# Four layers of a graph network: the first projection and its node scores as one product on TensorE and ScalarE beside the lookup of the block bounds

## The edit

The first linear layer leaves the list of generic linear layers. The two weight matrices and two columns blocks of four (each head's weights times `att_src` or `att_dst`, summed) are joined by VectorE into one right-hand side of 264 columns. During the 25 chunks of the bounds lookup TensorE transposes two groups of `X` and multiplies two groups a chunk, and ScalarE copies both out. The table is written in three parts; the message gathers wait for these three and for the first indices, which are copied before the masks are made. SyncE loads only two weight matrices and two rows before the step tables, the other 23 behind the ends of the steps.

```diff
+        proj_xT = flat[:, 0:4 * P].rearrange("p (k j c) -> p k j c", k=2, j=2)
+        proj_w = flat[:, 4 * P:6 * P + 2 * H]
+        proj_tmp = flat[:, 6 * P + 2 * H:7 * P + 2 * H]
...
 @block.sync
-            for n, w in enumerate(("gatT", "skipT", "WlT", "WrT")):
-                sp.dma_start(wts[:, n, :], A[w]).then_inc(s_in, 16)
...
+            for n, w in enumerate(("gatT", "skipT")):
+                sp.dma_start(wts[:, n, :], A[w]).then_inc(s_first, 16)
+            for n, b in enumerate(("att_src", "att_dst")):
+                sp.dma_start(rows[:, 1 + n, :], A[b].rearrange("h c -> (h c)").partition_broadcast(P)).then_inc(s_first, 16)
             sp.wait_ge(s_tab, 1)
...
             sp.wait_ge(s_ends, 16)
+            for n, w in enumerate(("WlT", "WrT")):
+                sp.dma_start(wts[:, 2 + n, :], A[w]).then_inc(s_in, 16)
...
+            for a, b in ((0, 24), (24, 40), (40, G)):
+                sp.wait_ge(s_pout, b)
+                sp.dma_start(tab_proj[a * P:b * P].rearrange("(g p) f -> p g f", p=P), TA[:, a:b, :]).then_inc(s_ptab, 16)
             sp.wait_ge(s_chains, 1)
             sp.dma_start(end_rows, ends.unsqueeze(0)).then_inc(s_ends, 16)
...
-            write_table(1, tab_proj, TA)
...
 @block.gpsimd
-            pool.wait_ge(s_tabw, 16)
+            pool.wait_ge(s_ptab, 48)
             pool.wait_ge(s_gidx, CHUNK)
...
 @block.tensor
-            tile_transposes(2 * CH, 2 * CH + WCH)
+            pe.wait_ge(s_x, 32)
+            pe.wait_ge(s_xpad, 1)
+            pe.wait_ge(s_wcat, 1)
+
+            def turn_rows(c):
+                if c >= 2:
+                    pe.wait_ge(s_ptc, c - 1)
+                for g in range(2 * c, min(2 * c + 2, G)):
+                    mm = nc.tensor.transpose(PS[:, c % 2, g % 2 * P:(g % 2 + 1) * P], X[:, g, :], ident[:])
+                mm.then_inc(s_ptr, 1)
+
+            def project_rows(c):
+                pe.wait_ge(s_ptc, c + 1)
+                for g in range(2 * c, min(2 * c + 2, G)):
+                    if g >= 2:
+                        pe.wait_ge(s_pout, g - 1)
+                    nc.tensor.matmul(PS[:, 6 + g % 2, 0:2 * P + 2 * H], proj_xT[:, c % 2, g % 2, :], proj_w, start=True, stop=True).then_inc(s_proj, 1)
+            for c in range(WCH + 1):
+                if c < WCH:
+                    tile_transposes(2 * CH + c, 2 * CH + c + 1)
+                    turn_rows(c)
+                if c:
+                    project_rows(c - 1)
             pe.wait_ge(s_in, 16 * NW)
...
-            linear(0)
...
 @block.scalar
-            linear(0)
+            def store_rows_turned(c):
+                act.wait_ge(s_ptr, c + 1)
+                if c >= 2:
+                    act.wait_ge(s_proj, 2 * c - 2)
+                n = min(2, G - 2 * c)
+                nc.scalar.copy(proj_xT[:, c % 2, 0:n, :].rearrange("p j c -> p (j c)"), PS[:, c % 2, 0:n * P]).then_inc(s_ptc, 1)
+
+            def store_projection(g):
+                act.wait_ge(s_proj, g + 1)
+                y = PS[:, 6 + g % 2, 0:2 * P + 2 * H]
+                nc.scalar.copy(TB[:, g, :], y[:, P + 2 * H:]).then_inc(s_pact, 1)
+                nc.scalar.copy(node_ad[:, g, 0:H], y[:, P + H:P + 2 * H]).then_inc(s_pact, 1)
+                nc.scalar.copy(TA[:, g, :], y[:, 0:XW]).then_inc(s_pact, 1)
+                act.wait_ge(s_pact, 3 * g + 3)
+                act.sem_inc(s_pout, 1)
+            act.wait_ge(s_pad, 16)
+            for c in range(WCH + 1):
+                if c < WCH:
+                    store_rows_turned(c)
+                if c:
+                    for g in range(2 * c - 2, min(2 * c, G)):
+                        store_projection(g)
...
 @block.vector
+            dve.wait_ge(s_first, 64)
+            link(v.tensor_copy(proj_w[:, 0:P], wts[:, 0, :]))
+            link(v.tensor_copy(proj_w[:, P + 2 * H:], wts[:, 1, :]))
+            for n, at in ((1, P), (2, P + H)):
+                link(v.tensor_tensor(proj_tmp, wts[:, 0, :], rows[:, n, :], ALU.mult))
+                link(v.tensor_reduce(proj_w[:, at:at + H], proj_tmp.rearrange("p (h c) -> p h c", h=H), AX.X, ALU.add))
+            dve.sem_inc(s_wcat, 1)
             link(v.memset(window_i[:, WCH * P:WALL], FAR))
             tile_stream(2 * CH, WCH, window_keys,
...
             dve.sem_inc(s_chains, 1)
+            v.tensor_copy(idx[:], srcs[:, 0:UNROLL]).then_inc(s_gidx, CHUNK)
             dve.wait_ge(s_x, 32)
             dve.wait_ge(s_in, 16 * NW)
-            linear()
+            dve.wait_ge(s_pout, G)
+            link(v.tensor_copy(node_ad[:, :, H:2 * H], TA[:, :, P:XW]))
             dve.wait_ge(s_ends, 32)
...
             dve.wait_ge(s_ends, 48)
-            for n, a in ((1, H), (2, 0)):
-                link(v.tensor_tensor(ACC[:, :, 0:P], TA[:, :, 0:P], row(n), ALU.mult))
-                link(v.tensor_reduce(node_ad[:, :, a:a + H], ACC[:, :, 0:P].rearrange("p g (h c) -> p g h c", h=H), AX.X, ALU.add))
-            link(v.tensor_copy(TA[:, :, P:XW], node_ad[:, :, H:2 * H]))
-            dve.sem_inc(s_tabr, 1)
-            v.tensor_copy(idx[:], srcs[:, 0:UNROLL]).then_inc(s_gidx, CHUNK)
```

More of the change, by code:

```diff
@@ L313, in __init__ @@
                 self.idx = [sem(f"{name}_indices_landed{i}") for i in range(UNROLL // QUARTER)]
-                self.got = [sem(f"{name}_gathered{i}") for i in range(RING)]
+                self.got = s_got
                 self.d = sem(f"{name}_onehot_ready")
@@ L317, in __init__ @@
                 self.done = sem(f"{name}_step_done")
+        s_got = [sem(f"rows_gathered{i}") for i in range(RING)]
         fall = Pass("fallback")
-        s_got = [sem(f"rows_gathered{i}") for i in range(16)]
         s_gidx = sem("gat_indices_ready")
@@ L369, in gnn @@
         s_fb16 = sem("gate_bias_ready")
+        s_first = sem("projection_weights_landed")
+        s_wcat = sem("projection_weights_joined")
+        s_ptr = sem("projection_inputs_turned")
+        s_ptc = sem("projection_turns_stored")
+        s_proj = sem("projection_ready")
+        s_pout = sem("projection_stored")
+        s_pact = sem("projection_parts_stored")
+        s_ptab = sem("projection_table_written")
         block = ctx.enter_context(nc.Block())
-        NW = 15 + 12
+        NW = 13 + 10
         x_in = A["x"]
@@ L504, in _ @@
             sp.wait_ge(s_ends, 16)
+            for n, w in enumerate(("WlT", "WrT")):
+                sp.dma_start(wts[:, 2 + n, :], A[w]).then_inc(s_in, 16)
+            sp.dma_start(wts[:, 4, 0:HID], A["L2_W1"]).then_inc(s_in, 16)
+            sp.dma_start(wts[0:HID, 5, :], A["L2_W2"]).then_inc(s_in, 16)
+            sp.dma_start(wts[:, 6, :], A["L3_W1"][0:P]).then_inc(s_in, 16)
+            sp.dma_start(wts[:, 7, :], A["L3_W1"][P:2 * P]).then_inc(s_in, 16)
+            sp.dma_start(wts[:, 8, :], A["L3_W2"]).then_inc(s_in, 16)
+            sp.dma_start(wts[:, 9, :], A["L3_Wg"][0:P]).then_inc(s_in, 16)
+            sp.dma_start(wts[:, 10, :], A["L3_Wt"][0:P]).then_inc(s_in, 16)
+            sp.dma_start(wts[:, 11, :], A["L3_Wg"][P:2 * P]).then_inc(s_in, 16)
+            sp.dma_start(wts[:, 12, :], A["L3_Wt"][P:2 * P]).then_inc(s_in, 16)
+            for h in range(2):
+                sp.dma_start(wts[h * DE:(h + 1) * DE, 13, :], A["L3_W1"][2 * P:2 * P + DE]).then_inc(s_in, 16)
+            for n, b in ((0, "L0_bias"), (3, "L1_b"), (4, "L2_b1"), (5, "L2_b2"), (6, "L3_b1"), (7, "L3_b2"),
+                         (8, "L3_bg"), (9, "L3_bt"), (10, "gamma"), (11, "beta")):
+                sp.dma_start(rows[:, n, 0:A[b].shape[0]], A[b].partition_broadcast(P)).then_inc(s_in, 16)
+            for a, b in ((0, 24), (24, 40), (40, G)):
+                sp.wait_ge(s_pout, b)
+                sp.dma_start(tab_proj[a * P:b * P].rearrange("(g p) f -> p g f", p=P), TA[:, a:b, :]).then_inc(s_ptab, 16)
             sp.wait_ge(s_chains, 1)
@@ L586, in _ @@
             for d, (tab, view) in enumerate(((tab_x, X[:, :, :]), (tab_y1, Y), (tab_y2, Y))):
-                write_table(2 + d, tab, view)
-                sp.wait_ge(s_tabw, 16 * (2 + d))
+                write_table(1 + d, tab, view)
+                sp.wait_ge(s_tabw, 16 * (1 + d))
                 if d == 0:
@@ L591, in _ @@
                 choose(sp, d, lambda: dense(d), lambda: refresh_all(fall, d))
-            write_table(5, tab_ps, TA[:, :, 0:P])
-            sp.wait_ge(s_tabw, 16 * 5)
+            write_table(4, tab_ps, TA[:, :, 0:P])
+            sp.wait_ge(s_tabw, 16 * 4)
             base_regs = [sp.alloc_register(f"base{k}") for k in range(16)]
@@ L623, in _ @@
             for k in range(LIN):
-                sp.wait_ge(s_tabr, 6 + k)
+                sp.wait_ge(s_tabr, 5 + k)
                 a, b = k * LIN, min((k + 1) * LIN, FULL)
@@ L699, in _ @@
             for d, (tab, w) in enumerate(((tab_x, P), (tab_y1, HID), (tab_y2, HID))):
-                pool.wait_ge(s_tabw, 16 * (2 + d))
-                choose(pool, d, lambda: pool.sem_inc(s_slot, 1), lambda: gathers(fall, d, tab, w, 2 + d))
-            pool.wait_ge(s_tabw, 16 * 5)
```

(20 more changed lines are left out.)

## What the kernel has to compute

```python
x_proj = (x @ W_gat.T).reshape(N, H, C)              # H = 4, C = 32
a_src = jnp.einsum('nhc,hc->nh', x_proj, att_src)
a_dst = jnp.einsum('nhc,hc->nh', x_proj, att_dst)
e = a_src[src] + a_dst[dst]
e = jnp.where(e > 0, e, NEG_SLOPE * e)
alpha = _segment_softmax(e, dst, N)
agg = jax.ops.segment_sum(alpha[:, :, None] * x_proj[src], dst, num_segments=N)
out = agg.reshape(N, OUT) + bias + x @ W_skip.T
x = _layernorm(x + jax.nn.elu(out), axis=-1)
```

## Where the time went without the edit

| what | before |
|---|---|
| time, median of 3 runs | 6082.98 us (6076.09 to 6088.81) |
| the profiled execution's own time | 6070.85 us |
| its span | 6069.0 us |
| TensorE, VectorE, ScalarE, GpSimd busy | 71%, 55%, 29%, 55% |
| mean granted TensorE clock | 0.714 |
| granted clock from 50 to 200 us, 210 to 350 us | 1.00, 0.50 |
| first step-start gather, first bounds gather that waits for VectorE | 22.7 us, 86.0 us |
| 7 rounds of `linear(0)` | 98 products of 415 ns, 49 transposes of 294 ns |
| first row gather of the message loop | 262.5 us |

### Its profile

How to read it: one execution, slowest core, us unless ns; L and a number is a source line. 1 busy time by engine, 2 the same in 40 slices (tenths; PEclk the granted TensorE clock), 3 DMA queues, 4 the chain that set the end, 5 groups by cost and what they waited for, 6 DMA issues and landing times.

```text
span 6069.0 us, 125277 instructions
## 1 busy us (share of the span) xinstructions
PE 4312.6 (71%) x29972; PEld 3578.2 (59%) x29973; DVE 3333.4 (55%) x9639; ACT 1765.2 (29%) x4590; POOL 3308.8 (55%) x3402
## 2 busy tenths in 40 slices
PE   1278888888888888269947773777777777777773
PEld 0256666666666666158847673556666656666653
DVE  6578888888888888820141116344443444444446
ACT  0122222222222222000020001555555555555543
POOL 4277777777777777000000001777777777777740
PEclk9655555555555555589969896888888888888877
DMA  3244444444444444155409881444444444444420
GB/s 93 55 111 121 120 117 121 116 120 120 117 121 118 117 121 118 26 181 201 159 0 376 341 332 38 105 105 104 105 104 105 106 105 104 104 105 106 106 57 22
DMA packets 551487, 743.92 MB, mean 123 GB/s; under 512 B 326990, under 2 KB 421750, under 8 KB 532455
## 3 DMA queue, kind: packets, MB, share of 16 engines
q1 hardware_dynamic: 442761, 516.06, 26.6%
q0 software_dynamic: 108512, 225.86, 16.1%
HBM read 640.04 MB, written 101.48 MB: 122 GB/s over the span
## 4 chain that ended last, share of the span: by engine, by line
POOL 34%; PE 25%; issue 19%; DVE 12%; DMA 5%; DVEq 2%; ACT 2%; POOLq 1%; SPq 1%; ACTq 0%
POOL work L713 25%; PE PS L936 10%; POOL work L692 8%; PE PS L918 7%; DMA region<-adj 3%; PE PS L873 3%; PE PS L848 2%; DVE ACC L1474 2%; DMA work<-tab_proj,idx 1%; PE PS L1022 1%; POOL work L657 1%; PE PS L842 1%; DVE region L1415 1%; DVEq L758 1%; PE PS L885 1%
## 5 line engine op out<-in xcount | busy, mean ns | idle before, releaser
L713 POOL DMA_INDIRECT work<-tab_ps,idx x1664 | 1583.8, 952 | 1843.8 <-DMA tab_ps<-region 1336.9
L692 POOL DMA_INDIRECT work<-tab_proj,idx x1664 | 1659.8, 997 | 623.7 <-issue 489.2
L918 PE MATMUL PS<-work,X 128*128 128x138 f32 x3328 | 1011.2, 459 | 291.0 <-DVE ACC L1474 287.8
L918 PEld LDWEIGHTS PS<-work,X 128*128 128x128 f32 x3328 | 799.5, 324 | 487.6 <-DVE ACC L1474 262.8
L992 PE MATMUL PS<-work,region 128*128 128x128 f32 x3328 | 594.3, 334 | 416.4 <-DVE ACC L1753 353.1
L1742 DVE TENSOR_TENSOR PS<-work,PS 128x512 f32<-128x512 f32 x416 | 289.2, 695 | 979.0 <-DMA work<-tab_ps,idx 953.5
L936 PE MATMUL PS<-region 128*128 128x96 bf16 (+1 forms) x7203 | 722.5, 263 | 141.7 <-DMA region<-adj 119.0
L992 PEld LDWEIGHTS PS<-work,region 128*128 128x128 f32 x3328 | 513.2, 235 | 456.3 <-DVE ACC L1753 439.3
L936 PEld LDWEIGHTS PS<-region 128*128 128x128 bf16 x7203 | 658.8, 156 | 205.3 <-issue 100.3
L873 PE MATMUL PS<-region 128*128 128x98 bf16 x3328 | 742.5, 358 | 3.1
L1753 DVE TENSOR_TENSOR ACC<-ACC,PS 128x128 f32 x1664 | 470.1, 283 | 261.4 <-DVE ACC L1753 108.5
(11 more groups left out here) (311 smaller groups left out, 4583.2 us busy)
## 6 DMA issues: line engine op xcount, KB each, us to landing
region<-adj SPq DMA_DIRECT2D x147, 1568.0 KB, 7.7
adj<-X SPq DMA_DIRECT2D x416, 196.0 KB
X<-place_rows SPq DMA_DIRECT2D x208, 256.0 KB
work<-place_rows SPq DMA_DIRECT2D x208, 256.0 KB
work<-in_edge_attr SPq DMA_DIRECT2D x1664, 32.0 KB
work<-tab_proj,idx POOLq DMA_INDIRECT x1664, 2.6
work<-tab_ps,idx POOLq DMA_INDIRECT x1664
X<-masks SPq DMA_DIRECT2D x52, 96.5 KB
```

The lines of the kernel that those rows point to most:

```text
L692: nc.gpsimd.indirect_dma_start(out=rows_in[:, k, 0:XW], out_offset=None, in_=tab_proj, in_offset=bass.IndirectOffsetOnAxis(ap=idx[:, k % U ...
L713: nc.gpsimd.indirect_dma_start(out=edge_got[:, q, PLACE[j], :], out_offset=None, in_=tab_ps, in_offset=bass.IndirectOffsetOnAxis(ap=idx[:, ...
L918: mm = nc.tensor.matmul(message_bank(j), D[:, k % 8, :], rows_in[:, k, :], start=True, stop=True)
```

## A guess before measuring

The prediction took the chain of waits in the first 305 us as the bound: 96 us from the shorter chain plus 13 for early tables, minus 2 and 10, is 97 us less: 5986 us, 5962 to 6020 in 8 of 10 cases.

## On the chip

New time over old: 0.9825, so faster.

| what | before | changed |
|---|---|---|
| time, median of 4 runs each | 6085.69 us (6076.09 to 6088.81) | 5978.73 us (5972.56 to 5981.51) |
| ratio, 95% interval | 1 | 0.9825 (0.9808 to 0.9842) |
| the profiled execution's own time, its span | 6070.85 us, 6069.0 us | 5972.56 us, 5970.7 us |
| TensorE, VectorE, ScalarE, GpSimd busy | 71%, 55%, 29%, 55% | 72%, 55%, 30%, 55% |
| mean granted TensorE clock | 0.714 | 0.714 |

What follows compares the result with a forecast made beforehand.

Steps and rivals of the forecast that it cites:

- a shorter chain of stages on different engines: First 305 us: linear layer (48 us), score passes (27) and table write (13.8) leave the chain; first chunk 96 us earlier.
- The new end of the chain: Start of the message loop: masks and VectorE's preparation end near 209 us, the 32 gathers at 203, instead of 305.7.
- The early tables: Before the lookup: 23 small loads no longer precede the step tables, 13 us less; joining the weights costs 2 us.
- The charge for a longer lookup: In the bounds lookup: 5 us added for hand-overs and 5 us for big transfers beside the 50 gathers.
- TensorE's and ScalarE's load: In the bounds lookup: TensorE's transposes and products and ScalarE's copies need some 2.3 us each of 2.6 a chunk.
- The slower case: TensorE's granted clock falls to 0.5 in the lookup, message loop 2% slower: about 6100 us; chance of slower 0.04.

## Looking back

### Why the prediction was right

The forecast was 5986 us, 97 us less than before, between 5962 and 6020; 5978.7 us was measured, 107 us less, and the profiled spans lie 98.3 us apart.

**The main cause: a shorter chain of stages on different engines.** The chain that led to the message loop's first chunk was lookup, then linear layer, then masks, then scores, then table write, then 32 gathers, one behind the other, and reached ScalarE's first copy of gathered scores at 305.8 us. Now the linear layer, the scores and most of the table write lie beside the lookup, and the gathers lie beside the masks and VectorE's preparation; the copy starts at 211.2 us, 94.6 us earlier. Putting parts back alone gives their price: the scores on VectorE with the table write behind them cost 49 us (6027.8 us), the projection behind the lookup instead of beside it 23 us (6001.4 us), both together 82 us (6060.5 us), and holding the first gather until VectorE is ready 20 us (5998.8 us). These prices overlap and are not to be added. The smaller part is less work: TensorE was busy for 4312.6 us before and 4314.3 us after, and VectorE did 48 us less, among it the four score passes of 27 us that had stood in the chain.

**The new end of the chain was found.** The forecast said that VectorE's side (209 us), not the gathers (203 us), would set the start of the loop, since masks and preparation now follow the lookup: 52 us from the start of the lookup's last operation to the first chunk. Measured were 53.8 us, from 157.4 to 211.2. The thirty-second gather was issued at 203.4 us and each landed within 2.6 us, so the gathers were done 5 us before the copy.

**The early tables.** The step: 23 small loads leave the queue ahead of the step tables, which gains 13 us, less 2 us for joining the weights, 11 in all. VectorE's wait for the masks ended at 37.7 instead of 53.3 us, 15.6 us earlier, and the lookup began 13.6 us earlier, at 71.6 instead of 85.2 us. The 13.6 against the 11 make this right to 3 us.

**The charge for a longer lookup was 4 us low, and half of it stood on a cause that was not there.** The step charged 5 us for hand-overs between TensorE, ScalarE and VectorE and 5 us for big transfers beside the gathers. The lookup became 14 us longer (from 71.5 to 85.8 us between its first operation and the start of its last), all of it waits for gathered bounds: 21.2 us instead of 5.7, while VectorE's wait for TensorE was 1.6 us (2.0 before). So the hand-overs cost nothing that the waits show, and the loads and table writes 14 us. With the table write alone taken out of the lookup, the waits were 12.4 us and the lookup ended 9.4 us earlier, as early as with the projection moved out too (148.0 and 148.4 us); with the later loads put back ahead, the 9.4 us wait at 81.5 us went and the lookup ended only 7.9 us later although it began 14.6 us later. So loads and table writes that were moved beside the lookup were paid for there, and the early start of the tables was used up entirely: the last operation of the lookup started at 157.4 us, as before (156.7), where the forecast had left a gain of 1 us. Moving the loads alone is worth 7.4 us at the first chunk, and nothing that the runs resolve in the total (5979.4 and 5978.7 us).

**TensorE's and ScalarE's load was over-sized.** The step said some 2.3 us a chunk of 2.6, nearly full. In 50 us in the middle of the lookup TensorE was busy for 27.5 and ScalarE for 21.4 us, 55% and 43%. The projection run by itself behind the lookup took 43 us for 25 chunks, 1.7 us each. There ScalarE's three copies of a group last 269, 174 and 292 ns, 735 in sum, but the two groups of a chunk follow each other at 0.62 us, because the copies overlap. The Trainium skill, page "ScalarE: Activation LUTs", section "What ACT_TABLE_LOAD costs", gives such an instruction 186 ns and 0.833 ns per column, with an overlap of about 93 ns between neighbours; by that a group's three copies would take an estimated 0.5 us. The trace agrees within 9% for the single copies, whose lengths would be 293, 189 and 296 ns by that figure, and has 0.62 us for the group. The error cost the forecast nothing, since neither figure reaches the 2.6 us of VectorE and GpSimd, but it made the expectation for the projection behind the lookup 17 us too high (40 us instead of 23).

**The slower case did not come.** The forecast gave 4% to the case that the granted clock falls during the lookup and the message loop comes out 2% slower. The clock did fall in the lookup, more than once, but the message loop was not slower: 2119.2 us between its first and its last chunk, against 2127.5, at a mean granted clock of about 0.5 in both.

**How close the number really was.** At the first chunk the forecast was 97 us and 94.6 were measured: the early tables gave 3 us more than charged, the lookup cost 4 us more, and the stretch behind it 2 us more. That the lookup ended where it was forecast is in part luck, since the two first errors offset each other.

**What stays open.** Between the 94.6 us at the first chunk and the 107 us of the medians lie 12 us. In the profiled pair the distance is 94.6 at the first chunk, 103.1 at the loop's end and 98.3 at the kernel's end, and executions of one kernel lie up to 24 us apart (6047.3 to 6070.9 with projection and scores both put back). Over all eight profiled kernels the loop took 2119 to 2128 us, the changed one being among the two shortest and the one before the longest. No run here assigns that remainder.

### What to carry to other kernels

Busy shares say nothing on a change like this one; look in the chain of waits for stages that stand in a row on different engines, and ask which of them need nothing from the one ahead. When a stage moves beside another, follow the data path too: here the engines did not disturb each other, and the bulk transfers that moved along did, because the lookup lives on short gathers. A gain on one of two parallel paths counts only up to the other: with the table written in one piece VectorE was ready 10 us earlier (178.2 instead of 187.8 us) and the time stayed the same, because the gathers then came last.

### What the runs showed of the hardware

**Short gathers beside bulk transfers.** From issue to landing the lookup's gathers took 2.6 us in the median in both kernels, but at most 3.4 us before and 9.4 us in the changed kernel. The view of that line, before and changed:

```profile
DMA to landing us min/median/max: 2.4/2.6/3.4
```

```profile
DMA to landing us min/median/max: 2.4/2.6/9.4
```

The late ones stand beside the 23 later loads and the write of the source indices, issued from 68 to 84 us, together 2.1 MB (9.4 us, issued at 81.5 us), beside a 1584 KB table write (7.8 us, issued at 114.4) and beside a 1056 KB one (5.9 us, issued at 140.0). With the table written behind the lookup VectorE's wait for gathers fell from 21.2 to 12.4 us, with the later loads put ahead of it to 14.1 us. The Trainium skill, page "DMA: Bandwidth & Descriptors", section "Queues, rings and completion order", says that each of the engines that move the data serves its queues in turn, one packet at a time. By that rule a short gather need not wait for a bulk transfer to end, only share with it. The trace does not bear this out: the two gathers landed at 122.2 and 145.9 us, and the two table writes, issued at 114.0 and 139.3 us and landing after 8.7 and 6.4 us, at 122.7 and 145.7 us. Each gather came in within 0.5 us of the end of the write that was issued just ahead of it. Whether it waited the write out or shared with it to the end, no run here tells.

**TensorE's clock with the work spread thin.** With the projection beside the lookup the granted clock moved between its two levels, 2.4 GHz (1.00) and 1.2 GHz (0.50), and a stretch of 10 us shows a mean in between. Three stretches of the changed kernel, and one inside the lookup of the kernel with the projection behind it:

```profile
80.00:90.00 10.00, 5.25 (x18) 3.31 (x16) 3.22 (x11) 3.27 (x18) 3.92 (x4) 0.75 0.30 77
...
120.00:130.00 10.00, 5.34 (x18) 4.07 (x19) 6.81 (x23) 2.58 (x14) 5.40 (x6) 0.53 0.27 68
130.00:140.00 10.00, 5.31 (x27) 3.33 (x26) 8.04 (x27) 5.59 (x29) 7.60 (x8) 0.98 0.17 53
```

```profile
91.00:101.00 10.00, 1.78 (x4) 0.73 (x4) 8.68 (x29) 0.00 (x0) 7.87 (x8) 1.00 0.14 48
```

In the changed kernel the clock fell in 80 to 90 us, where TensorE, after dense work, had paused for 4.7 us because a gather was late, and again near 119 us, at the start of a pause of 6.3 us. Near 139.8 us it fell without a long pause: TensorE had been busy for 5.3 of 10 us, with no gap over 1.4 us.

The granted clock that the view shows must be held against the instructions' own lengths. Transposes of one shape (L841) and groups of four products (L863) of the changed kernel:

```profile
75.60 0.48 PE L841 MATMUL PS<-ident,work 128*128 128x128 f32 x1 [0.90 <-DVE work L1384]
79.40 1.97 PE L863 MATMUL PS<-work 128*128 128x264 f32 x4
...
114.14 0.30 PE L841 MATMUL PS<-ident,work 128*128 128x128 f32 x1 [0.97 <-DVE ACC L1394]
114.49 1.06 PE L863 MATMUL PS<-work 128*128 128x264 f32 x4
...
139.91 0.45 PE L841 MATMUL PS<-ident,work 128*128 128x128 f32 x1 [1.36 <-DVE ACC L1394]
140.58 1.97 PE L863 MATMUL PS<-work 128*128 128x264 f32 x4
```

At 114 us the clock shown is 1.00, at 140 to 141 us it is 0.50, and the lengths differ as they should. But at 75 to 80 us it is shown as 1.00 too, and the instructions are as long as at 0.50. The same holds for the whole lookup of the kernel with the projection behind it, and for that of the kernel before: shown is 1.00, TensorE is busy for only about 11 of 70 us, and no transpose of the lookup is shorter than 0.42 us (0.45 in the mean). With the projection behind the lookup the groups of four products fall from 1.97 to 1.16 us near 149 us, after some microseconds of dense work, and the chunks, which had followed each other at 2.2 us, then do at 1.6 us; the clock shown stays at 1.00 throughout. So until the view shows its first change, its 1.00 is not what TensorE ran at; by the lengths TensorE ran its sparse work at the lower level, in the kernel before as well, and this corrects the 1.00 given above for 50 to 200 us as far as the lookup goes. The Trainium skill, page "TensorE: Matmul & The Clock Gate", section "What's actually happening", has half rate as the state of an idle engine. The lengths in these traces agree with that.

Half clock doubles the products' time or nearly so (1.06 and 1.97 us for four), and as far as the waits show it cost nothing here: VectorE waited for TensorE for 1.6 us in the whole lookup.
